# A third buffer for the rows that mixing reads, with the loop over images written for six

## The diff under test

`by_query` has three buffers in place of two, numbered `r`. The relay for an image waits for the mixing of the image three before it, in place of two before it. All three buffers are cleared and have their pad rows filled. Since the other buffers still alternate between two, the loop over images is written out for six (nine turns of six images, with three images ahead of the loop and seven behind it, in place of thirty turns of two with three on either side).

```diff
--- before.py
+++ after.py
@@ -930,15 +930,13 @@
 
 def attention_walk(eng, image):
 
-    image(0, 0)
-    image(0, 1)
-    image(1, 0)
-    with eng.Fori(1, B // 2 - 2) as i:
-        image(i, 1)
-        image(i + 1, 0)
-    image(B // 2 - 2, 1)
-    image(B // 2 - 1, 0)
-    image(B // 2 - 1, 1)
+    for g in range(3):
+        image(g // 2, g % 2, g % 3)
+    with eng.Fori(0, (B - 6) // 6) as j:
+        for g in range(6):
+            image(3 * j + (g + 3) // 2, (g + 3) % 2, g % 3)
+    for g in range(3 + (B - 6) // 6 * 6, B):
+        image(g // 2, g % 2, g % 3)
 
 
 def before(i, b, n=1):
@@ -995,7 +993,7 @@
         q_on = two(sb, "q_on", [128, 3, NPAD])
         k_on = two(sb, "k_on", [128, 3, N])
         by_head = [sb(f"by_head{k}", [ROWS_P, PER_GROUP, 2 * N]) for k in range(GROUPS)]
-        by_query = two(sb, "by_query", [128, SLOTS, 2 * N])
+        by_query = [sb(f"by_query{r}", [128, SLOTS, 2 * N]) for r in range(3)]
         low = two(sb, "low", [128, 2, 2])
         prob = [two(sb, f"prob{k}_", [128, 2, 256]) for k in range(2)]
         prob_t = two(sb, "prob_t", [128, 2, H, NPAD])
@@ -1022,7 +1020,7 @@
         fence, pool_fence, sp_fence = sem("fence"), sem("pool_fence"), sem("sp_fence")
         block = ctx.enter_context(nc.Block())
         tiles = ((0, T0), (1, T1))
-        CONSTS, ZEROED, SETUP, PADS = 16 * 21, 4, 14, 8
+        CONSTS, ZEROED, SETUP, PADS = 16 * 21, 4, 15, 10
 
         def quad(i, b, q, ahead):
 
@@ -1091,7 +1089,7 @@
             load_v(0, 0)
             load_qk(1, 0)
 
-            def image(i, b):
+            def image(i, b, r):
                 sp.wait_ge(mixed, NQ * (2 * i + b))
                 sp.sem_inc(sp_fence)
                 if exists(*after(i, b, 3)):
@@ -1118,10 +1116,11 @@
             for b in range(2):
                 nc.gpsimd.memset(v[b][:], 0.0).then_inc(setup, 1)
                 nc.gpsimd.memset(v32[b][:], 0.0).then_inc(setup, 1)
-                nc.gpsimd.memset(by_query[b][:], 0.0).then_inc(setup, 1)
                 nc.gpsimd.memset(q_on[b][:], 0.0).then_inc(setup, 1)
                 for k in range(2):
                     nc.gpsimd.memset(prob[k][b][:], 0.0).then_inc(setup, 1)
+            for r in range(3):
+                nc.gpsimd.memset(by_query[r][:], 0.0).then_inc(setup, 1)
             nc.gpsimd.memset(rinv_wide[:], 0.0).then_inc(setup, 1)
             nc.gpsimd.memset(o_t[:], 1.0).then_inc(setup, 1)
             pool.wait_ge(setup, SETUP)
@@ -1144,22 +1143,22 @@
                 nc.gpsimd.tensor_copy(view(v32[b][:], [2 * HD, 2 * H], [1, HD]),
                                       view(v[b][:, 0, :], [HD, 2 * H], [1, HD])).then_inc(v32_done, 1)
 
-            def relay(i, b, k):
+            def relay(i, b, r, k):
                 g = 2 * i + b
                 pool.wait_ge(squared, GROUPS * g + k + 1)
-                pool.wait_ge(mixed, atleast0(NQ * (g - 1)))
+                pool.wait_ge(mixed, atleast0(NQ * (g - 2)))
                 pool.sem_inc(pool_fence)
                 for slot, (cc, bank) in enumerate(members(k)):
                     row = SUB * HG * (cc // 2) + 2 * bank + cc % 2
                     for s in range(2):
                         to = HALF_ROWS * s + row
-                        pool.dma_start(by_query[b][to:to + HG * (SUB - 1) + 1:HG],
+                        pool.dma_start(by_query[r][to:to + HG * (SUB - 1) + 1:HG],
                                        by_head[k][SLOTS * SUB * s:SLOTS * SUB * (s + 1), slot, :]).then_inc(relayed[k], 16)
 
-            def image(i, b):
+            def image(i, b, r):
                 for k in range(GROUPS):
                     if exists(*after(i, b)):
-                        relay(*after(i, b), k)
+                        relay(*after(i, b), (r + 1) % 3, k)
                 widen(i, b)
                 if exists(*after(i, b, 3)):
                     blocks(*after(i, b, 3))
@@ -1167,7 +1166,7 @@
             blocks(0, 0)
             blocks(0, 1)
             for k in range(GROUPS):
-                relay(0, 0, k)
+                relay(0, 0, 0, k)
             blocks(1, 0)
             attention_walk(pool, image)
 
@@ -1206,7 +1205,7 @@
                                                 start=True, stop=True)
                 last.then_inc(dots_done, 1)
 
-            def mix(i, b, q):
+            def mix(i, b, r, q):
                 g, n = 2 * i + b, number(i, b, q)
                 if q == 0:
                     for k in range(GROUPS):
@@ -1217,7 +1216,7 @@
                     for u in range(2):
                         rows, to = HALF_ROWS * s, HALF_ROWS * u
                         last = nc.tensor.matmul(mix_ps[s][to:to + HALF_ROWS, 0:2 * N], mix_w[rows:rows + HALF_ROWS, :],
-                                                by_query[b][rows:rows + HALF_ROWS, 2 * q + u, :], start=True, stop=True)
+                                                by_query[r][rows:rows + HALF_ROWS, 2 * q + u, :], start=True, stop=True)
                 last.then_inc(mixed, 1)
 
             def turn(i, b, q):
@@ -1293,9 +1292,9 @@
                 if part == 5:
                     project(i, b)
 
-            def image(i, b):
+            def image(i, b, r):
                 for q in range(NQ):
-                    mix(i, b, q)
+                    mix(i, b, r, q)
                     if exists(*quad(i, b, q, -1)[:2]):
                         turn(*quad(i, b, q, -1))
                     if q < 4 and exists(*before(i, b, 2)):
@@ -1395,9 +1394,10 @@
         @block.vector
         def _(dve):
             dve.wait_ge(setup, SETUP)
+            for r in range(3):
+                for rows in (32, 96):
+                    nc.vector.memset(by_query[r][rows:rows + 32], 1.0).then_inc(pads, 1)
             for b in range(2):
-                for rows in (32, 96):
-                    nc.vector.memset(by_query[b][rows:rows + 32], 1.0).then_inc(pads, 1)
                 nc.vector.memset(v32[b][:, :, :, HD:HD + 1], 1.0).then_inc(pads, 1)
             dve.wait_ge(const_in, CONSTS)
             nc.vector.tensor_reduce(odd_of[:], view(head_of[:], [1, 2], [2, HG // 2]), AX_X, ALU.add).then_inc(pads, 1)
```

## What the kernel has to compute

```python
dots = jnp.einsum('bhnd,bhmd->bhnm', qgr, kgr)        # qgr, kgr: Q factors of q and k
attn_g = dots * dots * grassman_scale
cat = jnp.concatenate([attn_g, attn_g], axis=1)
mixed = jnp.einsum('oc,bcnm->bonm', conv_w, cat) + conv_b[None, :, None, None]
attn = jax.nn.softmax(mixed, axis=-1)
out = jnp.einsum('bhnm,bhmd->bhnd', attn, v)
```

## Where the time went without the edit

| what | before |
|---|---|
| median of 3 runs (lowest to highest) | 3237.29 us (3226.27 to 3243.86) |
| the profiled execution's own time | 3225.75 us |
| its span | 3224.1 us |
| TensorE busy, whole span | 2617.1 us (81%) |
| VectorE busy | 2310.5 us (72%) |
| ScalarE busy | 1913.8 us (59%) |
| GpSimd busy | 985.2 us (31%) |
| TensorE busy, 1600 to 1800 us (attention) | 188.33 us of 200 |
| DMA share, 1600 to 1800 us | 0.79 |
| relay DMAs of attention | 1536, 106.9 KB each, median 6.2 us from issue to landing |

### Its profile

One profiled execution on the slowest core, in us unless ns is written; L12 is line 12 of the kernel. 1 busy time (PEld: TensorE's weight loads), 2 busy tenths in 40 slices (PEclk: granted clock), 3 DMA queues, 4 the chain that ended last, 5 costly groups with the idle time before them and its releaser, 6 DMA issues. The chain is left out here.

```text
span 3224.1 us, 83207 instructions
## 1 busy us (share of the span) xinstructions
PE 2617.1 (81%) x28296; PEld 1536.8 (48%) x28296; DVE 2310.5 (72%) x4462; ACT 1913.8 (59%) x3844; POOL 985.2 (31%) x1739
## 2 busy tenths in 40 slices
PE   7988888399997004999999999999999996678776
PEld 3443443277775002555555555555555553455444
DVE  7999999544443973666677766676676675888888
ACT  5656655333332002776777767776677773677776
POOL 0000000000000014666667666675666661000000
PEclk9888889699999555998999989999898998788998
DMA  2222222144446103777777877786677782112212
GB/s 68 67 60 67 65 65 62 40 116 131 130 132 121 21 23 89 157 161 149 160 162 166 163 151 154 157 166 148 150 164 160 149 159 78 52 66 81 73 66 74
DMA packets 338596, 356.24 MB, mean 110 GB/s; under 512 B 187212, under 2 KB 270253, under 8 KB 338415
## 3 DMA queue, kind: packets, MB, share of 16 engines
q0 software_dynamic: 125920, 180.22, 27.4%
q1 hardware_dynamic: 172446, 164.13, 18.6%
q10 hardware_dynamic: 40176, 11.21, 1.6%
HBM read 114.51 MB, written 71.96 MB: 58 GB/s over the span
## 5 line engine op out<-in xcount | busy, mean ns | idle before, releaser
L1156 POOL DMA_DIRECT2D d_by_query<-d_by_head x1536 | 885.0, 585 | 494.7 <-ACT d_by_head L1340 423.7
L1416 DVE TENSOR_REDUCE d_low<-d_mix_ps 128x2 f32<-128x456 f32 x768 | 450.3, 628 | 479.8 <-PE d_mix_ps L1219 479.8
L1348 ACT ACTIVATE d_prob<-d_mix_ps,d_low 128x228 f32<-128x228 f32 x1536 | 565.7, 451 | 304.4 <-DVE d_low L1416 304.3
L1219 PE MATMUL d_mix_ps<-d_by_query,d_mix_w 64*64 64x456 f32 x3072 | 399.2, 588 | 99.0 <-ACT d_prob L1348 57.5
L1426 DVE COPY d_prob_t<-d_turn_ps 128x480 f32<-128x480 f32 x768 | 465.8, 648 | 0.8 <-PE d_turn_ps L1233 0.8
L1340 ACT ACTIVATE d_by_head<-d_dots_ps 120x1368 f32<-120x1368 f32 x256 | 335.7, 1311 | 70.5 <-PE d_dots_ps L1204 66.0
L1233 PEld LDWEIGHTS d_turn_ps<-d_ident,d_prob 60*128 60x128 f32 x6144 | 228.0, 142 | 290.5 <-issue 290.5
L1626 PE MATMUL e_hid_ps<-e_part,e_w1q 96*128 96x384 bf16 x1368 | 284.0, 354 | 85.1 <-DVE e_part L1779 85.1
L1204 PE MATMUL d_dots_ps<-d_k_on,d_q_on 16*120 16x228 f32 x3072 | 282.1, 393 | 9.0 <-issue 5.8
L1233 PE MATMUL d_turn_ps<-d_ident,d_prob 60*128 60x60 f32 x6144 | 280.4, 233 | 0.9 <-DVE d_prob_t L1426 0.9
L1191 PE MATMUL d_dots_ps<-d_qk_t,d_rinv_wide 32*32 32x228 f32 x3072 | 85.2, 378 | 212.3 <-DVE d_mix_w L1409 210.5
(11 more groups left out here) (168 smaller groups left out, 4201.5 us busy)
## 6 DMA issues: line engine op xcount, KB each, us to landing
d_by_query<-d_by_head POOLq DMA_DIRECT2D x1536, 106.9 KB, 6.2
s_qk_t<-b_qk_t SPq DMA_DIRECT2D x64, 342.0 KB, 3.0
d_qk_t<-s_qk_t SPq DMA_DIRECT2D x64, 342.0 KB, 3.4
a_window<-windows SPq DMA_DIRECT2D x49, 306.0 KB, 2.8
a_patch_t<-patches_t SPq DMA_DIRECT2D x49, 256.0 KB, 3.0
s_h<-d_res SPq DMA_DIRECT2D x128, 85.5 KB
e_h<-s_h SPq DMA_DIRECT2D x38, 288.0 KB, 3.6
e_h_again<-s_h SPq DMA_DIRECT2D x38, 288.0 KB, 2.9
```

Of the source, the lines that this page charges most:

```text
L1156: pool.dma_start(by_query[b][to:to + HG * (SUB - 1) + 1:HG], by_head[k][SLOTS * SUB * s:SLOTS * SUB * (s + 1), slot, :]).then_inc(relayed[ ...
L1219: last = nc.tensor.matmul(mix_ps[s][to:to + HALF_ROWS, 0:2 * N], mix_w[rows:rows + HALF_ROWS, :], by_query[b][rows:rows + HALF_ROWS, 2 * q ...
L1348: last = nc.scalar.activation(prob[q % 2][s][:, c, 0:N], mix_ps[s][:, N * c:N * c + N], ACT.Exp, scale=-1.0, bias=low[q % 2][:, s, c:c + 1])
L1416: nc.vector.tensor_reduce(low[q % 2][:, s, :], mix_ps[s][:, 0:2 * N].rearrange("p (c n) -> p c n", c=2), AX_X, ALU.min).then_inc(lows_done, 1)
```

## On the chip

Slower: a run takes 4.5% more time than it did.

| what | before | after |
|---|---|---|
| median (lowest to highest) | 3231.78 us (3222.58 to 3243.86) | 3372.84 us (3368.85 to 3391.99) |
| ratio, 95% interval | | 1.0446 [1.0390, 1.0501] |
| the profiled execution's own time, its span | 3225.75, 3224.1 us | 3373.99, 3372.3 us |
| TensorE busy, whole span | 2617.1 us | 2703.5 us |
| TensorE clock, share of full, 1400 to 2600 us | 0.96 | 0.90 |

What follows compares the result with a forecast made beforehand. TensorE was taken to set the pace in steady attention (busy 188.3 of 200 us), with the setup not overlapped. The setup's 16.4 us, zero for the rest, on 3237 us gave 3253 us, range 3237 to 3266.

Steps and rivals of the forecast that it cites:

- the setup gets 16.4 us longer: Before attention's first matmul: one more buffer cleared on GpSimd, 4.7 us, two more VectorE memsets, 2 x 5.85 us, nothing overlapping.
- the freed wait: Relay's wait for the last mixing of two images earlier; claimed 0.45 us of slack, so removing it starts no relay earlier.
- nothing to win at the loop's end: Attention loop's turns: fewer with six images, same order per engine; TensorE's gap before first mixing mostly 0.29 us; counted zero.
- TensorE's wait for late relays: Steady attention, 36.8 us in 1200 us, from 13.9 us of issuing behind the squares, then landing; expected to stay.

## Afterwards

### Why the prediction was wrong

The main cause, outright: the loop body of six images is too long to be held near TensorE, so its code is fetched again in every turn, and TensorE stands when it is late and then runs at a lower clock. The change measured 1.0446 [1.0390, 1.0501], 141 us more. With the loop written for six images and only two buffers the kernel took 3345.86 us (1.0395), with it written for six on TensorE alone 3350.83 us (1.0380); in the changed kernel TensorE's instruction queue carries 143 packets of 16 KB between 1400 and 2600 us, in the kernel before none.

Point by point:

- The prediction said that the setup gets 16.4 us longer, all on the path. Right: TensorE's first attention matmul starts 16.8 us later, and with the third buffer allocated and cleared but never used the kernel took 3243.39 us, 1.0040 [1.0006, 1.0074] of the kernel before.
- It said that the freed wait had 0.45 us of slack, so a third buffer starts no relay earlier. Right: in every one of the 64 images, before the change and after it, the first DMA of the relay starts 0.71 to 0.86 us after the squares that it carries, so the wait for the mixing held nothing back. The loop's and the setup's parts, 3.95% and 0.40%, leave 0.1% of the 4.46%. The three-image wait was not run by itself.
- It said that the walk written for six turns its loop less often, that the order on each engine stays, and that there is "nothing to win at the loop's end": "I count zero". This step failed. It asked what the jump costs in a body of two images, where TensorE's code is held and nothing is fetched, and took a longer body to be free. What the runs showed in place of zero, all with two buffers and a change to TensorE's loop alone: with a body of six images 121 us, with four 174 us, with no loop at all 94 us (interval 72 to 139 us). The kernel with all engines' loops written for six lost 116 us.
- It expected TensorE's wait for late relays to stay at about 37 us in 1200 us. It reads 48.3 us, but most of that is, as far as the runs show, the fetch after the jump: eight of the 20 waits come once a turn and make 33.1 us, and with each relay DMA cut to a twelfth the loop of six still has 3.2 to 3.6 us under that name at the head of each turn, where the loop of two has none. That leaves about 15 us for the other twelve waits, less than the 36.8 us before; why the relays were less often late is not shown.

The price has two causes and works in two ways. The first cause is fetching straight code: with no loop at all it costs 94 us with full relays and nothing (2.5 us less) with the relays cut to a twelfth, so it is the traffic of the relays that makes these fetches late. The second is the jump back to code that is no longer there: with the relays cut to a twelfth, the loop of six on TensorE alone is 78 us above the loop of two, for nine turns with eight jumps back. The two do not add up: 94 + 78 = 172 us, and with full relays the loop of six on TensorE alone cost 121 us. Each stall costs twice, as idle time and by the clock behind it. After a stall of 3.45 us TensorE's granted clock was at 0.50 for the next 7 us, which is 1.2 GHz of its 2.4, and at 0.88 on average over the 32 us after that. And in the changed kernel 86.4 of the 148.2 us by which the profiled span grew are the same matmuls taking longer; of the other 61.8 us, in which TensorE stood idle, 15.7 us are its longer wait in the setup. The other engines' longer code costs less: with the loop written for six on SyncE, GpSimd, ScalarE and VectorE and for two on TensorE the kernel took 3263.88 us, 1.0104 [1.0069, 1.0140]; ScalarE stood 2.9 us on average once in each turn (23.3 us, 8 times).

The Trainium skill bears on this in "Runtime: NRT & Kernel Launch", section "Instruction fetch mechanics". It says that code is fetched in blocks of 16 KiB, the next one while the current one executes, and that crossing from one to the next is mostly hidden. The traces agree with the blocks (192 packets, 3.15 MB); "mostly hidden" holds with the relays cut to a twelfth (2.5 us less than the loop of two), not beside full ones (94 us more). It also says that a taken branch whose target is not in the current window of two pages forces a fetch before execution goes on. The traces agree where the body has six images (3.2 to 3.6 us at each jump back). In the kernel with no loop 169 - 30 = 139 more packets brought in the code of 56 more images (64 written out, where the loop of two writes out 8), which is 2.5 packets or 41 KB an image. By that count the loop of two, about 81 KB or five blocks, does not fit two pages either, and it fetched nothing in 1200 us; here the measurement decides, and TensorE keeps more than two blocks. The same section of the Trainium skill says that TensorE's store is 128 KiB; an estimate from that figure and the count is that two images (81 KB) fit and four (163 KB) do not, which is what the packets show. It names the stall at a branch as one reason why kernels prefer full unrolling where possible; here the loop of two, which fits, is faster than the code with no loop (ratio 1.0327).

What stays open: why a fetch is late beside the relays. With full relays the DMA share was 0.73 and with thin ones, cut to a twelfth, 0.21, but no run separates waiting for a DMA engine from slower memory. Nor was a size between two and four images run.

### What to carry to other kernels

Before a loop body is lengthened, count its code on the busiest engine and look at the instruction queues in the profile: a body that fits has no packets in the steady stretch, one that doesn't has them in every turn. Where a rotation of three would need a body three times as long, that price has to stand in the sum, and here the longer loop's part was 116 us (measured with two buffers) to 127 us (what is left of the 141 us without the third buffer's 14 us), over seven times the 16 us that were predicted for the setup. A stall on TensorE costs more than its own length, because what follows can run at half clock: with thin relays each stall was 3.2 to 3.6 us, and each jump back cost 9.8 us.

### What the runs showed of the hardware that was not expected

- Straight code with no loop costs TensorE 94 us (interval 72 to 139 us) with the DMA engines at a share of 0.73, and nothing measurable at 0.21.
- A turn of six fetches more than its code: with six on TensorE alone 143 packets in 1200 us with a turn of 148 us (by the distance of its stalls) make 17.6 packets a turn, where six images of straight code take 15.
- The relays' traffic costs the kernel before more than the waits in its name. With each relay DMA cut to a twelfth the kernel is 79 us faster, where those waits add up to 41.3 us over attention; the granted clock goes from 0.96 to 1.00 between 1400 and 2600 us.
- A gap inside a group of like matmuls with no wait between them, such as 3 transposes, 5.52 us of nothing and 13 more, was the sign of missing code here, and so was a wait put down to a DMA that came back once a turn.
